# Splitting the first expert weights inside the second attention of a fused graph and transformer layer

**Profiler page.** How to read it: one execution, slowest core, us unless ns; L and a number is a source line. 1 busy time by engine, 2 the same in 40 slices (tenths; PEclk the granted TensorE clock), 3 DMA queues, 4 the chain that set the end, 5 groups by cost and what they waited for, 6 DMA issues and landing times.

```text
span 1582.1 us, 33224 instructions
## 1 busy us (share of the span) xinstructions
PE 1412.1 (89%) x12723; PEld 658.4 (42%) x12723; DVE 1055.1 (67%) x2240; ACT 967.7 (61%) x1175; POOL 1033.6 (65%) x558
## 2 busy tenths in 40 slices
PE   3788799999999999999968899999999987469996
PEld 1233344444444444432544133333333323457775
DVE  6477576767677676751466778888888805756564
ACT  1344688888888888889333156666666673312322
POOL 3000488888877888889566368888888897723331
PEclk9899999999999999999979599999999999569999
DMA  6787302020202111102058101212110016611100
GB/s 133 180 183 184 93 8 61 8 61 8 61 10 59 34 34 35 34 21 81 7 163 259 48 9 29 48 22 44 30 33 15 16 48 122 198 50 56 44 25 6
DMA packets 72426, 101.35 MB, mean 64 GB/s; under 512 B 34124, under 2 KB 50189, under 8 KB 71568
## 3 DMA queue, kind: packets, MB, share of 16 engines
q1 hardware_dynamic: 49584, 58.84, 13.9%
q0 software_dynamic: 18304, 35.67, 10.2%
q10 hardware_dynamic: 4384, 4.72, 0.9%
HBM read 82.49 MB, written 28.76 MB: 70 GB/s over the span
## 4 chain that ended last, share of the span: by engine, by line
PE 74%; DVE 11%; POOL 6%; issue 3%; DMA 2%; ACT 2%; SPq 1%; DVEq 0%; POOLq 0%; ACTq 0%
PE ps L1256 19%; PE ps L1355 12%; PE ps L1153 12%; PE ps L1197 6%; POOL arena L761 4%; DVE amax L1786 4%; PE ps L1211 3%; PE ps L1549 2%; PE ps L1541 2%; PE ps L1439 2%; POOL arena L812 2%; PE ps L1543 2%; PE ps L1542 1%; DVE arena L1634 1%; PE ps L1551 1%
## 5 line engine op out<-in xcount | busy, mean ns | idle before, releaser
L761 POOL TENSOR_TENSOR arena<-arena 128x1024 f32<-128x1024 f32 x208 | 491.7, 2364 | 127.8 <-ACT arena L1001 101.2
L1256 PE MATMUL ps<-arena 128*64 128x512 f16 (+1 forms) x3072 | 387.9, 383 | 21.1 <-DVE amax L1680 15.6
L1680 DVE CUSTOM_DVE_ANT_0 arena<-ps,arena 128x512 bf16<-128x512 f32 x512 | 341.0, 691 | 86.7 <-PE ps L1256 84.8
L1786 DVE TENSOR_REDUCE amax<-ps 128x1 f32<-128x512 f32 x512 | 335.2, 689 | 76.2 <-PE ps L1153 74.1
L949 ACT ACTIVATE arena<-ps 128x1024 f32<-128x1024 f32 x256 | 261.3, 1024 | 169.6 <-PE ps L1153 164.2
L812 POOL TENSOR_TENSOR arena<-arena 128x1024 f32<-128x1024 f32 x128 | 302.0, 2376 | 96.0 <-ACT arena L949 90.7
L1153 PE MATMUL ps<-arena 96*32 96x512 f16 (+1 forms) x4096 | 297.6, 394 | 18.5 <-DVE amax L1786 7.4
L1256 PEld LDWEIGHTS ps<-arena 128*64 128x64 f16 (+1 forms) x3072 | 172.0, 109 | 311.5 <-issue 129.3
L1001 ACT ACTIVATE arena<-ps 128x1024 f32<-128x1024 f32 x256 | 261.0, 1020 | 64.0 <-PE ps L1256 57.8
L979 ACT ACTIVATE ps<-arena 128x1024 f32<-128x1024 uint8 x258 | 265.1, 1028 | 10.8 <-PE ps L1306 2.6
L1355 PE MATMUL ps<-arena 128*64 128x512 f32 x1024 | 265.1, 596 | 4.3 <-ACT arena L1001 4.1
(11 more groups left out here) (182 smaller groups left out, 1590.6 us busy)
## 6 DMA issues: line engine op xcount, KB each, us to landing
arena<-in_L_ffn_W POOLq DMA_DIRECT2D x32, 512.0 KB, 4.5
arena<-in_adj POOLq DMA_DIRECT2D x16, 512.0 KB, 8.3
arena<-gnn_q SPq DMA_DIRECT2D x21, 256.0 KB, 4.6
gnn_q<-arena SPq DMA_DIRECT2D x16, 256.0 KB, 4.9
gnn_k<-arena SPq DMA_DIRECT2D x16, 256.0 KB, 5.4
gnn_v<-arena ACTq DMA_DIRECT2D x16, 256.0 KB, 5.0
arena<-gnn_v SPq DMA_DIRECT2D x8, 512.0 KB, 6.0
arena<-in_L_ffn_W POOLq DMA_DIRECT2D x16, 256.0 KB, 5.7
```

Of the source, the lines that this page charges most:

```text
L761: pool.tensor_tensor(total, first, A.p[:, n % RING, :], ALU.add).then_inc(A.s.summed, 1)
L1256: m = pe.matmul(bank[c:c + A.dim, :], weights[:, c:c + A.dim], moving, start=start, stop=stop, skip_group_check=onto)
L1680: nc.vector.tensor_tensor_reduce(out=A.junk[:, u % 2, :], in0=bank, in1=mask_rows[:, qt, mb * BLOCK:(mb + 1) * BLOCK], scale=1.0, scalar=- ...
L1786: nc.vector.tensor_reduce(amax[:, u // NB, u % NB:u % NB + 1], ps[:, 6 + job % 2, :], AX.X, ALU.max)\
```

**Starting point.**

- time, median of 3 runs: 1578.13 us (1576.38 to 1579.61)
- the profiled execution, its own time: 1583.86 us
- its span: 1582.1 us
- busy in the span: PE, DVE, ACT, POOL: 89%, 67%, 61%, 65%

**Computes.**

```python
def layer(x, adj, gnn, ffn):                      # x: 2048 x 256, adj: 2048 x 2048
    n = norm(x)                                   # 1. attention over the graph: masked, 8 heads of 64
    s = (n @ Wq_h) @ (n @ Wk_h).T / 8 - 1e16 * (1 - max(adj, eye))
    x = x + sum_h softmax(s) @ (n @ Wv_h) @ Wo_h
    n = norm(x)                                   # 2. attention without a mask: 8 heads of 32
    o = concat_h(softmax(q_h @ k_h.T / sqrt(32)) @ v_h) @ Wo + bo
    t = norm(n + o) * ln1_g + ln1_b
    e = argmax(t @ gate_W + gate_b)               # 3. one of 8 experts for each token
    y = gelu(t @ W1[e] + b1[e]) @ W2[e] + b2[e]   # W1: 8 x 256 x 1024, W2: 8 x 1024 x 256
    return x + y * softmax(t @ gate_W + gate_b)[e]
```

**Change tried.** The 16 chunks of W1 leave the stretch before the attention. The sync engine (SP) now issues their loads during the attention; in every eighth step ScalarE copies a chunk to its high part and, four steps later, GpSimd subtracts to get the low part. The normalising half of `base_of` moves from GpSimd to ScalarE, which needs the negative scaled means; VectorE makes them with one more small instruction in the norm. The first two chunks of W2 are loaded by SP as well, and the semaphores are renumbered to fit.

```diff
+        def weights_of(n):
+            c = n % W
+            if n < W:
+                src = fW["W1"][c // 2, (c % 2) * P:(c % 2 + 1) * P, :].unsqueeze(1)
+            else:
+                src = fW["W2"][c // 2, (c % 2) * 512:(c % 2 + 1) * 512, :].rearrange("(c p) d -> p c d", p=P)
+            return w_in[:, n % 2, :].rearrange("p (a b) -> p a b", b=FF if n < W else D), src
...
# SP, second_attention
+                def load_weights(n):
+                    if n >= 2:
+                        sp.wait_ge(s_w_split, n - 1)
+                    dst, src = weights_of(n)
+                    sp.dma_start(dst, src).then_inc(s_w_in[n % 2], 16)
+                for n in range(2):
+                    load_weights(n)
                 next_row(0, 0)
                 for h in range(HEADS):
                     next_row(h, 1)
+                    if h == 0:
+                        load_weights(2)
                     if h >= 1:
                         sp.wait_ge(F.s.pv, T * h + LAG)
                         if h + 2 < HEADS:
                             load_keys(F, h + 2, (h + 2) % 3)
+                        load_weights(2 * h + 2)
                         denominators_to_columns(h - 1)
...
                             store_head(h - 1, qp)
+                    load_weights(2 * h + 3)
...
# GpSimd
-            pool.wait_ge(G.s.proj_used, T)
-            load_weights(0, first_weights(0), FF)
-            for c in range(W):
-                if c + 1 < W:
-                    if c >= 1:
-                        pool.wait_ge(s_w_split, 2 * c)
-                    load_weights(c + 1, first_weights(c + 1), FF)
-                pool.wait_ge(s_w_in[c % 2], 16 * (c // 2 + 1))
-                pool.tensor_copy(chunk(w1h, c), w_in[:, c % 2, :]).then_inc(s_w_split, 1)
-                low_part(c, chunk(w1h, c), chunk(w1l, c), 2 * c + 1)
...
             def base_of(t):
                 if t == 0:
-                    pool.wait_ge(s_x1, 16)
-                    pool.wait_ge(F.s.nx, T)
                     pool.wait_ge(F.s.bias, 3)
-                pool.tensor_scalar(xs[:, t, :], xs[:, t, :], mv[:, t, 0:1], rstd[:, t:t + 1], ALU.subtract, ALU.mult)\
-                    .then_inc(s_base, 1)
-                pool.wait_ge(s_base, 2 * t + 1)
+                pool.wait_ge(s_normed1, t + 1)
                 pool.tensor_tensor(xs[:, t, :], xs[:, t, :], bias_o, ALU.add).then_inc(s_base, 1)
 
             for s in range(F_END):
                 for qp, g in step_tiles(s):
                     if g % 2 == 1:
                         add_pair(qp, g)
+                if s % 8 == 5 and s // 8 < W:
+                    c = s // 8
+                    pool.wait_ge(s_w_hi, c + 1)
+                    low_part(c, chunk(w1h, c), chunk(w1l, c))
                 if s % 8 == 7 and s // 8 < T:
                     base_of(s // 8)
...
# ScalarE, second_exps
+                def first_high(c):
+                    act.wait_ge(s_w_in[c % 2], 16 * (c // 2 + 1))
+                    nc.scalar.activation(chunk(w1h, c), w_in[:, c % 2, :], ACT.Copy).then_inc(s_w_hi, 1)
+                def first_norm(t):
...
+                    nc.scalar.activation(xs[:, t, :], xs[:, t, :], ACT.Identity, bias=neg_mean[:, t:t + 1],
+                                         scale=rstd[:, t:t + 1]).then_inc(s_normed1, 1)
                 for s in range(F_END + 3):
                     tiles = step_tiles(s)
                     if (0, s) in tiles:
                         exp_unit(0, s)
+                    if s % 8 == 1 and s // 8 < W:
+                        first_high(s // 8)
+                    if s % 8 == 3 and s // 8 < T:
+                        first_norm(s // 8)
...
# VectorE, layer_norm
                 norm_factors(A.s.ln, A.s.sqrt, source, mv, 1)
+                if A is F:
+                    nc.vector.scalar_tensor_tensor(out=neg_mean[:, :], in0=mv[:, :, 0], scalar=-1.0, in1=rstd,
+                                                   op0=ALU.mult, op1=ALU.mult).then_inc(s_neg_mean, 1)
```

More of the change, by code:

```diff
@@ L377, in fused_graph_ffn @@
         s_in_hi = sem("turned_input_high_out")
-        s_adj = [sem(f"adj_in{t}") for t in range(T)]
+        s_adj = [sem(f"adj_in{i}") for i in range(4)]
         s_adj_diag = sem("adj_diag")
@@ L390, in fused_graph_ffn @@
         s_w_in = [sem(f"expert_weights_in{i}") for i in range(2)]
+        s_w_hi = sem("expert_weights_high")
+        s_w_in_late = [sem(f"late_expert_weights_in{i}") for i in range(2)]
         s_w_split = sem("expert_weights_split")
@@ L394, in fused_graph_ffn @@
         s_ln2 = sem("second_norm")
+        s_normed1 = sem("first_norm_kept")
         s_base = sem("residual_with_bias")
@@ L444, in turned_bank, with chunk @@
             return ps[:, (4, 7)[t % 2], 0:D]
+        W = 2 * EXPERTS
+        def chunk(w, c):
+            return w[:, c * 1024:(c + 1) * 1024]
+        def weights_of(n):
[5 more added lines that the diff above has]
+            return w_in[:, n % 2, :].rearrange("p (a b) -> p a b", b=FF if n < W else D), src
         def projected_beside(t):
@@ L744, in _ @@
                     pool.wait_ge(s_mask, t - 2)
-                pool.dma_start(mask_rows[:, t, :], adj[t * P:(t + 1) * P, :]).then_inc(s_adj[t], 16)
+                pool.dma_start(mask_rows[:, t, :], adj[t * P:(t + 1) * P, :]).then_inc(s_adj[t % 4], 16)
             def add_probabilities(A):
@@ L770, in _, with load_weights, low_part @@
                 split_weights(w, fws[n], 3 + n)
[L771 to L784, removed]
-                pool.tensor_tensor(lo, w_in[:, n % 2, :], hi, ALU.subtract).then_inc(s_w_split, 1)
-            def chunk(w, c):
-                return w[:, c * 1024:(c + 1) * 1024]
-            W = 2 * EXPERTS
-            pool.wait_ge(G.s.proj_used, T)
-            load_weights(0, first_weights(0), FF)
-            for c in range(W):
-                if c + 1 < W:
-                    if c >= 1:
-                        pool.wait_ge(s_w_split, 2 * c)
-                    load_weights(c + 1, first_weights(c + 1), FF)
-                pool.wait_ge(s_w_in[c % 2], 16 * (c // 2 + 1))
-                pool.tensor_copy(chunk(w1h, c), w_in[:, c % 2, :]).then_inc(s_w_split, 1)
-                low_part(c, chunk(w1h, c), chunk(w1l, c), 2 * c + 1)
-            for n in range(2):
-                pool.wait_ge(s_w_split, 2 * (W - 1 + n))
-                load_weights(W + n, second_weights(n), D)
+            def load_weights(n):
+                dst, src = weights_of(n)
+                pool.dma_start(dst, src).then_inc(s_w_in_late[n % 2], 16)
+            def low_part(n, hi, lo):
+                pool.tensor_tensor(lo, w_in[:, n % 2, :], hi, ALU.subtract).then_inc(s_w_split, 1)
             def add_pair(qp, g):
@@ L814, in high_in @@
             def high_in(c):
-                pool.dma_start(chunk(w2h, c).rearrange("p (a b) -> p a b", b=D), second_weights(c))\
+                pool.dma_start(chunk(w2h, c).rearrange("p (a b) -> p a b", b=D), weights_of(W + c)[1])\
                     .then_inc(s_w2h[c // (W // 2)], 16)
@@ L856, in _ @@
                     pool.wait_ge(s_w2h[c // (W // 2)], 16 * W // 2)
-                pool.wait_ge(s_w_in[n % 2], 16 * (n // 2 + 1))
-                low_part(n, chunk(w2h, c), chunk(w2l, c), 2 * W + c)
+                if c < 2:
+                    pool.wait_ge(s_w_in[n % 2], 16 * (n // 2 + 1))
+                else:
+                    pool.wait_ge(s_w_in_late[n % 2], 16 * (c // 2))
+                low_part(n, chunk(w2h, c), chunk(w2l, c))
                 if c + 2 < W:
-                    pool.wait_ge(s_w_split, 2 * W + c + 1)
-                    load_weights(n + 2, second_weights(c + 2), D)
+                    pool.wait_ge(s_w_split, n + 1)
+                    load_weights(n + 2)
             pool.wait_ge(s_lists, 1)
@@ L958, in evacuate @@
                     nc.scalar.activation(dst[rows, :], ps[rows, bank, :], ACT.Copy).then_inc(done, 1)
+                def first_high(c):
+                    act.wait_ge(s_w_in[c % 2], 16 * (c // 2 + 1))
+                    nc.scalar.activation(chunk(w1h, c), w_in[:, c % 2, :], ACT.Copy).then_inc(s_w_hi, 1)
+                def first_norm(t):
+                    if t == 0:
+                        act.wait_ge(s_x1, 16)
+                        act.wait_ge(F.s.nx, T)
+                        act.wait_ge(s_neg_mean, 1)
+                    nc.scalar.activation(xs[:, t, :], xs[:, t, :], ACT.Identity, bias=neg_mean[:, t:t + 1],
+                                         scale=rstd[:, t:t + 1]).then_inc(s_normed1, 1)
                 for s in range(F_END + 3):
@@ L1060, in _ @@
             root(0)
-            act.wait_ge(s_neg_mean, 1)
+            act.wait_ge(s_neg_mean, 2)
             for t in range(HALF):
@@ L1556, in _ @@
             pe.wait_ge(s_route, ROUTE_DONE)
-            pe.wait_ge(s_w_split, 2 * 2 * EXPERTS + 2 * EXPERTS)
+            pe.wait_ge(s_w_split, 2 * W)
             for i in range(2):
@@ L1830, in raw_mask @@
             def raw_mask(t):
```

(4 more changed lines are left out.)

**Forecast.** The prediction took the kernel to be bound in turn by whatever feeds TensorE. Its terms, -8 - 4 + 1 + 3 = -8 us, plus perhaps some microseconds from the clock, gave 1569 us, range 1558 to 1577 us.

**Effect.** The kernel needs nearly the same time, 0.3% less.

The kernel after took 1572.93 us (median of 8 runs, 1570.58 to 1574.2), the kernel before 1578.49 us in the same comparison (8 runs, 1573.93 to 1580.34). The ratio is 0.997, with a 95% interval from 0.996 to 0.998. By the medians the change gains 5.6 us, where 9 had been forecast. Its profiled execution took 1572.97 us, close to the median; the one of before, with 1583.86 us, had been 5.4 us over this median.

What follows compares the result with a forecast made beforehand.

Steps and rivals of the forecast that it cites:

- 9 had been forecast: Whole kernel: terms summing to -8 us, a better clock perhaps saving some microseconds more; likeliest time 1569 us.
- the two engines hold each other up there: Norm ahead of the second attention: tile pairs take 0.64 us with GpSimd idle, 2.94 to 3.50 us while it works.
- three pairs of normalised tiles back at 0.64 us: Norm ahead of the second attention: emptying GpSimd saves 9.93 minus 1.92, or 8.0 us, all on the path.
- About 4 us back from the first head's queries: After the projections: the 8.07 us wait for the first head's queries shortens by about 4 us without W1 loads.
- Some microseconds more at the start of the attention: Attention start, granted clock 0.62: a shorter pause before it may save some microseconds more.
- One microsecond in all for the middle of the attention: Mid-attention: ScalarE's insertions vanish in gaps or are caught up, GpSimd has about 14% idle; 1 us allowed in all.
- the 0.4 of the forecast: Attention: ScalarE's added work besides the 1.02 us copy, about 0.4 us in every eighth step.
- About 3 us lost in the last head: Last head, GpSimd and ScalarE on the chain: two chunks and two norms cost together about 3 us.
- The feared case: Attention: 16 insertions each stall TensorE 1.0 us, late GpSimd pairs 0.5 us more; 24 against 12, 1590 us; slower overall: 0.07.

**Why the prediction was right in direction and too large in size.**

**The main cause of the gain is that GpSimd no longer works beside VectorE in the norm.** The forecast said that the two engines hold each other up there, and the runs bear it out from both sides. With four casts and four subtractions of GpSimd put back into the norm of the new kernel, and no transfer of weights, it took 1579.97 us against 1571.48, 8.5 us more, and the norm 19.84 us against 11.4. With one wait added to the old kernel, so that GpSimd starts on the weights only when the last tile is normalised, it took 1571.12 us against 1577.94: by the medians the whole gain of the change, with nothing moved into the attention. A normalised tile of 128x256 takes 0.40 us alone and 2.28 us when it meets a subtraction of 2.12 us; VectorE's subtraction that reads PSUM (128x512) takes 0.68 us in either case. The Trainium skill, "SBUF — State Buffer", section "Who interferes with whom", says that VectorE and GpSimd share one pair of SBUF ports as an exclusive lock, held for a whole instruction, that `tensor_scalar` in its two-port mode takes it, and that an instruction with two SBUF inputs contends with a GpSimd instruction that reads SBUF. The traces agree: a held instruction ends within 0.2 us of the end of GpSimd's, the instruction with a PSUM input is untouched, and `tensor_tensor` on 8 columns with both inputs in SBUF took up to 1.98 us for 0.18.

**The step that failed is the size of this term: three pairs of normalised tiles back at 0.64 us, 8.0 us for the kernel.** The sum was right for the one execution that the profile showed (19.39 to 11.43 us), but it was subtracted from the median of other executions. In two more traces of the old kernel the same stretch took 17.13 and 16.41 us, and the mean over the three is 6.2 us gained. What decides is how soon GpSimd's next cast follows the start of a pair. The last pair took 3.49 us with the cast 0.16 us behind its start, 1.39 us with 0.27, and 0.65 us with 1.44, where GpSimd had waited for a load. A warning was in sight: the profiled execution took 1583.86 us, 5.7 us over the median of the timed runs.

**About 4 us back from the first head's queries: mis-sized, 1.9 us.** The chain of waits showed 8.07 us of transfer, but TensorE had value products to do meanwhile. It stood still only for the end of it, 2.4, 0.7 and 2.2 us in the three traces of the old kernel. In the new one that pause is gone, and the stretch up to the first reduced block is 1.9 us shorter in the mean. What the length of a transfer on the chain hides is read from the idle time of the engine that waits for it.

**Some microseconds more at the start of the attention, from a shorter pause ahead of it and so a better clock: 2.9 us, where one had been put into the forecast.** From the first block of maxima to the sixth step the old kernel took 65.0 to 65.4 us at a mean granted clock of 0.66 to 0.74, the new one 61.9 and 62.6 us at 0.75 to 0.76. Of TensorE's two levels, 1.2 and 2.4 GHz, the lower one held there for 44.4, 34.2 and 36.8 us in the three traces of the old kernel, in which TensorE had just stood still for the queries for 2.4, 0.7 and 2.2 us, and for 30.7 us in both of the new one, without that pause. (In the second old trace the transfer of the first head's row maxima took 3.87 us and not 1.75, so 2.1 us of its time lie in that transfer.) A longer pause in the norm does not matter: with GpSimd's work put back there the stretch took 62.67 us, again with 30.7 us at the lower level and no pause for the queries. With the old kernel's weights merely begun after the norm it took 65.57 us, with 43.7 us at the lower level behind a pause of 2.6 us. So the gain goes with the pause for the queries and with what lengthens it, the transfers of W1 beside them. But the casts and subtractions of W1 leave the attention's first steps at the same time, and the three were not tried apart: the cause of the 2.9 us is not shown. In the other direction the projections cost about 0.5 us more.

**One microsecond in all for the middle of the attention, as the insertions would vanish in gaps: right.** From the sixth step to step 112 it took 346.25 to 346.29 us before and 347.25 to 347.27 after, in every trace. But the reason given, idle time in plenty, was too easy. With every chunk split twice, the same stretch took 380.6 us: the first split costs 1.0 us and the second 33.3. In the new kernel GpSimd is busy for 87.6 of 100 us there, which leaves it some 3 us idle in each eight steps (25.9 us). A second subtraction of 2.1 us would fit into that by the sum, and yet with it and the second copy the exponentials begin to wait for GpSimd's pairs and TensorE for the exponentials. ScalarE's share of the norm takes 0.59 us and not the 0.4 of the forecast.

**About 3 us lost in the last head: 1.1 us in the mean.** That stretch took 58.4, 58.3 and 56.8 us before and 58.9 us after. The two longer ones of before had a mean granted clock of 0.97 in it, the third and both of after 1.00; at the same clock the cost is 2.1 us, from one trace of before.

**The sum and the time of the whole.** These errors go both ways, so the traces' sum of -8.6 us lies close to the forecast of 9 in part by luck. The timed medians differ by only 5.6 us (8 runs each) and 6.5 us (31 and 10 runs). The three profiled executions of before have a mean of 1579.4 us, 1.5 us over the median of its 31 runs, and the two of after 1571.3 us, 0.2 us under theirs, which covers most of the difference between 8.6 and 6.5. What is left is less than the scatter of the old kernel, whose runs reach from 1572.49 to 1581.47 us. The kernel with the one wait warns in the same way: its profiled execution gained 2.8 us over the mean of the old ones, its median 6.8 us, and no trace shows where the other 4 us are. The feared case, every insertion stalling TensorE by 1 us and more, did not come with one split, which cost 1.0 us over some 13 insertions; with two splits it was 2.5 us for each.

**What to carry to other kernels.**

Before moving GpSimd's work into another stage, look at what VectorE does beside it: if VectorE is on the chain there and works on SBUF, a single wait that lets it finish first can be worth the whole rearrangement (here 1571.12 against 1571.48 us). If the profiled execution is slower than the median of the timed runs, part of what the trace offers to save may already be missing from the median; a collision whose length depends on alignment has to be read from several traces. A pipeline with gaps took one insertion for almost nothing and the next for 2.5 us each time, so a small measured cost says nothing about the next one.

**What the runs showed that had not been expected.**

- VectorE instructions on 8 columns with both inputs in SBUF took 1.43 and 1.98 us beside GpSimd's subtractions and 0.95 us beside a cast, and 0.18 us without: a chain of tiny instructions is as exposed as the large ones.
- A shift of 0.1 us between two engines went with a norm of 17.13 us in place of 19.39. The collision does not explain the scatter of the times: the old kernel's spread over 9.0 us (31 runs), but the old kernel with the weights after the norm, which has no collision there, spread over 9.7 us (10 runs), and the new one over 5.2 us (10 runs).
- A second copy and a second subtraction per eight steps, 3.2 us of work on two engines beside a TensorE at 97%, cost about 47 us in 16 places.
